# Second pass: the constant T added on POOL to the scaled x, in place of a matmul per token block

**Profiler page.** How to read it: one execution, slowest core, us unless ns; L and a number is a source line. 1 busy time by engine, 2 the same in 40 slices (tenths; PEclk the granted TensorE clock), 3 DMA queues, 4 the chain that set the end, 5 groups by cost and what they waited for, 6 DMA issues and landing times.

```text
span 1574.6 us, 27913 instructions
## 1 busy us (share of the span) xinstructions
PE 1533.5 (97%) x10008; PEld 1273.0 (81%) x10008; DVE 1239.1 (79%) x2321; ACT 936.7 (59%) x1580; POOL 901.4 (57%) x705
## 2 busy tenths in 40 slices
PE   6999999999999999999968999999999999999997
PEld 6677777777777777777546999999999999999997
DVE  6678888888888888888575777777777777777776
ACT  5666666666666666666443555555555555555554
POOL 0367777777777777777973444444444444444443
PEclk9999999999999999999977999999999999999999
DMA  9666666666666666665742899999999999999996
GB/s 356 219 213 205 220 211 224 211 218 216 211 224 209 225 211 217 214 217 181 261 173 100 312 417 418 419 421 422 421 420 421 420 422 421 423 420 421 420 421 251
DMA packets 94056, 473.42 MB, mean 301 GB/s; under 512 B 10320, under 2 KB 11360, under 8 KB 44768
## 3 DMA queue, kind: packets, MB, share of 16 engines
q1 hardware_dynamic: 93920, 471.65, 78.2%
HBM read 303.83 MB, written 167.77 MB: 299 GB/s over the span
## 4 chain that ended last, share of the span: by engine, by line
PE 94%; DVE 2%; POOL 2%; issue 1%; DMA 1%; ACT 1%; SPq 0%; POOLq 0%; DVEq 0%; ACTq 0%
PE ps L499 21%; PE ps L468 13%; PE ps L629 7%; PE ps L616 7%; PE ps L506 6%; PE ps L607 4%; PE ps L605 4%; PE ps L604 4%; PE ps L606 4%; PE ps L637 4%; PE ps L636 4%; PE ps L638 4%; PE ps L592 4%; PE ps L531 3%; PE ps L524 3%
## 5 line engine op out<-in xcount | busy, mean ns | idle before, releaser
L418 POOL TENSOR_TENSOR stage<-ring,r_bc 128x1024 f32<-128x1024 f32 x128 | 303.9, 2374 | 404.3 <-DVE ps L1033 398.5
L913 DVE BATCH_NORM_STATS2 bnst<-ring 128x6 f32<-128x512 f32 x512 | 316.1, 680 | 56.3 <-ACT ring L696 56.3
L499 PE MATMUL ps<-ring,ATs 128*128 128x512 f32 x768 | 354.0, 597 | 0.6 <-ACT soft L683 0.5
L1033 DVE TENSOR_TENSOR ps<-ps,stage 128x512 f32<-128x512 f32 x256 | 179.1, 700 | 156.9 <-PE ps L607 156.9
L1039 DVE TENSOR_TENSOR ring<-ps,ring 128x1024 f32<-128x1024 f32 x256 | 300.6, 1216 | 1.4 <-ACT ps L772 1.4
L696 ACT ACTIVATE ring<-ps 128x1024 f32<-128x1024 f32 x256 | 248.1, 1021 | 54.5 <-PE ps L468 53.9
L766 ACT ACTIVATE stage<-ps,Tcol,rstd 128x512 f32<-128x512 f32 x256 | 187.3, 779 | 131.0 <-PE ps L638 131.0
L468 PE MATMUL ps<-ident,stage 128*128 128x128 f32 x2048 | 246.8, 274 | 10.4 <-DMA stage<-in_x_dram 9.1
L772 ACT ACTIVATE ps<-ps 128x512 f32<-128x512 f32 x256 | 149.0, 582 | 171.5 <-DVE ps L1033 171.5
L468 PEld LDWEIGHTS ps<-ident,stage 128*128 128x128 f32 x2048 | 228.5, 141 | 12.5 <-issue 5.8
L499 PEld LDWEIGHTS ps<-ring,ATs 128*128 128x128 f32 x768 | 136.0, 190 | 124.0 <-issue 122.4
(11 more groups left out here) (147 smaller groups left out, 2717.5 us busy)
## 6 DMA issues: line engine op xcount, KB each, us to landing
stage<-in_x_dram SPq DMA_DIRECT2D x128, 1024.0 KB, 5.2
ring<-in_x_dram SPq DMA_DIRECT2D x128, 1024.0 KB, 13.5
out_dram<-ring SPq DMA_DIRECT2D x128, 1024.0 KB, 11.8
attn_spill<-attn SPq DMA_DIRECT2D x128, 256.0 KB, 2.2
attn<-attn_spill SPq DMA_DIRECT2D x128, 256.0 KB, 13.6
ring<-in_L_conv_Wq_dram SPq DMA_DIRECT2D x1, 1024.0 KB, 8.2
ring<-in_L_conv_Mk_dram SPq DMA_DIRECT2D x1, 256.0 KB, 5.1
ring<-in_L_conv_Mv_dram SPq DMA_DIRECT2D x1, 256.0 KB, 4.1
```

The lines of the kernel that those rows point to most:

```text
L418: pool.tensor_tensor(xr[:, i % 2, :, :], xt, r_bc[:, b % 2, :].unsqueeze(1).to_broadcast([P, 4, CC]), ALU.mult).then_inc(xr_ready, 1)
L499: pe.matmul(bank, ATs[:, par, c, :], ring[:, n % X_SLOTS, c * ST:(c + 1) * ST], start=(c == 0), stop=False, skip_group_check=True)
L913: ins = dve.bn_stats(bnst[:, s // SB % 2, c, s % SB, :], ring[:, s % X_SLOTS, c * ST:(c + 1) * ST])
```

**Old kernel.**

| | before |
|---|---|
| time, median of 3 | 1576.81 us |
| profiled execution, time / span | 1576.49 us / 1574.6 us |
| granted TensorE clock, mean | 0.985 |
| PE busy | 1533.5 us (97%) |
| DVE busy | 1239.1 us (79%) |
| ACT busy | 936.7 us (59%) |
| POOL busy | 901.4 us (57%) |
| DMA moved | 473.42 MB, mean 301 GB/s |
| chain that ended last | PE 94%, DVE 2%, POOL 2% |

**Task.**

```python
q = jnp.einsum('bhwc,dc->bhwd', x, Wq) + bq          # x here is gn(x)
attn = jnp.einsum('bnc,kc->bnk', q.reshape(b, h * w, c), Mk)
attn = jax.nn.softmax(attn, axis=1)
attn = attn / (EPS_L1 + attn.sum(axis=2, keepdims=True))
out = jnp.einsum('bnk,ck->bnc', attn, Mv) + bv
out = (out - mean) * jax.lax.rsqrt(var + EPS_BN) * gamma + beta   # over all tokens
out = out + gn(x)
y = x + where(out > 0, out, 0.2 * out)
```

**Patch.** PE's fourth matmul of each token block (neg_ones by Trow) goes, and POOL adds T, spread over all partitions in T_bc, to xr in a second operation in place. rstd and T are spread over the partitions by transposes of a column repeated 128 times, in place of a diagonal made on POOL and multiplied by ones, and of a two-row split of T. The helpers for these rows on POOL, DVE and ACT go.

```diff
@@ -132,14 +132,9 @@
         MvC = sb("MvC", [P, CH, K])
         MvS = sb("MvS", [P, CM, K])
         MvT2 = sb("MvT2", [P, CM, K])
-        rdiag = sb("rdiag", [P, CM, P])
+
         r_bc = sb("r_bc", [P, 2, CC])
-        Tpair = sb("Tpair", [P, 2, CM])
-        Trow_hi = sb("Trow_hi", [2, CC], F32R)
-
-        Trow = sb("Trow", [P, 2, CC], F32R)
-        neg_ones = sb("neg_ones", [P, P], F32R)
-        row_mask = sb("row_mask", [P, 1])
+        T_bc = sb("T_bc", [P, 2, CC])
 
         xs = stage[:, :, :].rearrange("p s (j c) -> p s j c", j=4)
         zs = stage[:, 0, :].rearrange("p (s c n) -> p s c n", s=2, c=CM)
...
@@ -397,17 +387,8 @@
             pool.wait_ge(bn_sbuf, 5)
             pool.tensor_tensor(guess[:, :], var_b[:, :], half_neg[:, :], ALU.pow).then_inc(bn_guess, 1)
 
-            def spread_rstd(b):
-
-                if b >= 1:
-                    pool.wait_ge(r_psum, b)
-                for c in range(CM):
-                    ins = pool.tensor_scalar(rdiag[:, c, :], ident[:, :], rstd[:, b, CM + c:CM + c + 1], 1.0, ALU.mult, ALU.mult)
-                ins.then_inc(rdiag_ready, 1)
-
-            pool.wait_ge(rstd_ready, B)
-            spread_rstd(0)
             for i in range(NS):
+
                 b = i // SB
                 pool.wait_ge(x2_loaded[i % X_SLOTS], loads(x2_loaded, i))
                 if i % SB == 0:
@@ -416,9 +397,12 @@
                     pool.wait_ge(tok_summed[1], i - 1)
                 xt = ring[:, i % X_SLOTS, :].rearrange("p (t c) -> p t c", t=4)[:, :, CC:C]
                 pool.tensor_tensor(xr[:, i % 2, :, :], xt, r_bc[:, b % 2, :].unsqueeze(1).to_broadcast([P, 4, CC]),
-                                   ALU.mult).then_inc(xr_ready, 1)
-                if i % SB == 0 and b + 1 < B:
-                    spread_rstd(b + 1)
+                                   ALU.mult).then_inc(xr_scaled, 1)
+                if i % SB == 0:
+                    pool.wait_ge(T_bc_ready, b + 1)
+                pool.wait_ge(xr_scaled, i + 1)
+                pool.tensor_tensor(xr[:, i % 2, :, :], xr[:, i % 2, :, :],
+                                   T_bc[:, b % 2, :].unsqueeze(1).to_broadcast([P, 4, CC]), ALU.add).then_inc(xr_ready, 1)
 
         @block.tensor
         def _(pe):
@@ -565,23 +549,35 @@
 
             def weights(b):
                 pe.wait_ge(MvS_ready, b + 1)
+
+                if b == 0:
+                    pe.wait_ge(r_bc_ready, 1)
+                else:
+                    pe.wait_ge(T_bc_ready, b)
                 for c in range(CM):
                     mm = pe.transpose(aux_b[:, c * P:(c + 1) * P], MvS[:, c, :], ident[:, :])
                 mm.then_inc(Wc_psum, 1)
 
-            def rows(b):
-
-                pe.wait_ge(rdiag_ready, b + 1)
-                pe.wait_ge(Wc_lo_ready, b + 1)
-                pe.matmul(aux_b[:, 0:CC], ones[:, :], rdiag[:, :, :].rearrange("p c n -> p (c n)"), start=True, stop=True)\
-                  .then_inc(r_psum, 1)
-
-            def constants(b):
-
-                pe.wait_ge(Tpair_ready, b + 1)
+            def spread_scale(b):
+
+                if b == 0:
+                    pe.wait_ge(rstd_ready, B)
+                else:
+                    pe.wait_ge(Wc_lo_ready, b + 1)
+                for c in range(CM):
+                    mm = pe.transpose(aux_b[:, CC + c * P:CC + (c + 1) * P], rstd[:, b, CM + c:CM + c + 1].to_broadcast([P, P]),
+                                      ident[:, :])
+                mm.then_inc(r_psum, 1)
+
+            def spread_constant(b):
+
+                if b == 0:
+                    pe.wait_ge(bn_self, 7)
+                    pe.wait_ge(Wc_lo_ready, 1)
                 pe.wait_ge(r_bc_ready, b + 1)
                 for c in range(CM):
-                    mm = pe.matmul(aux_b[0:2, c * P:(c + 1) * P], Tpair[:, :, c], ident[:, :], start=True, stop=True)
+                    mm = pe.transpose(aux_b[:, CC + c * P:CC + (c + 1) * P], Tcol[:, b, CM + c:CM + c + 1].to_broadcast([P, P]),
+                                      ident[:, :])
                 mm.then_inc(T_psum, 1)
 
             def turn_attn(i):
@@ -593,18 +589,14 @@
                 mm.then_inc(attnT_ready, 1)
 
             def token_side(i, h):
-                b = i // SB
                 if i >= 1:
                     pe.wait_ge(y_ready[h], i)
-                if i % SB == 0 and h == 0:
-                    pe.wait_ge(Trow_ready, b + 1)
                 for t in range(2):
                     tok = slice((2 * h + t) * P, (2 * h + t + 1) * P)
                     bank = half_b[:, h, 1, t, :]
                     pe.matmul(bank, attnT_hi[:, i % 3, tok], Wt_hi[:, :], start=(t == 0), stop=False, skip_group_check=True)
                     pe.matmul(bank, attnT_hi[:, i % 3, tok], Wt_lo[:, :], start=False, stop=False, skip_group_check=True)
-                    pe.matmul(bank, attnT_lo[:, i % 3, tok], Wt_hi[:, :], start=False, stop=False, skip_group_check=True)
-                    mm = pe.matmul(bank, neg_ones[:, :], Trow[:, b % 2, :], start=False, stop=(t == 1), skip_group_check=True)
+                    mm = pe.matmul(bank, attnT_lo[:, i % 3, tok], Wt_hi[:, :], start=False, stop=(t == 1), skip_group_check=True)
                 mm.then_inc(tok_filled[h], 1)
 
             def turn_back(i, h):
@@ -638,15 +630,14 @@
                     pe.matmul(q_b[:, c, :], W_lo, attnT_hi[:, i % 3, :], start=False, stop=True, skip_group_check=True)\
                       .then_inc(q_filled, 1)
 
+            spread_scale(0)
             token_weights()
             weights(0)
             turn_attn(0)
             pe.wait_ge(Wt_lo_ready, 1)
-            rows(0)
             turn_attn(1)
-            constants(0)
+            spread_constant(0)
             channel_side(0)
-            pe.wait_ge(neg_ones_ready, 1)
 
 
             for i in range(NS + 1):
@@ -665,9 +656,9 @@
                     if i % SB == 2:
                         weights(b + 1)
                     if i % SB == 3:
-                        rows(b + 1)
+                        spread_scale(b + 1)
                     if i % SB == 4:
-                        constants(b + 1)
+                        spread_constant(b + 1)
                 if i + 1 < NS:
                     channel_side(i + 1)
 
@@ -741,16 +732,18 @@
                 act.wait_ge(Wc_psum, b + 1)
                 act.activation(Wc_hi[:, b % 2, :], aux_b[:, 0:CC], ACT.Copy).then_inc(Wc_hi_ready, 1)
 
-            def copy_rows(b):
+            def copy_scale(b):
                 act.wait_ge(r_psum, b + 1)
                 if b >= 2:
 
+                    act.wait_ge(xr_scaled, SB * (b - 1))
+                act.activation(r_bc[:, b % 2, :], aux_b[:, CC:2 * CC], ACT.Copy).then_inc(r_bc_ready, 1)
+
+            def copy_constant(b):
+                act.wait_ge(T_psum, b + 1)
+                if b >= 2:
                     act.wait_ge(xr_ready, SB * (b - 1))
-                act.activation(r_bc[:, b % 2, :], aux_b[:, 0:CC], ACT.Copy).then_inc(r_bc_ready, 1)
-
-            def copy_constants(b):
-                act.wait_ge(T_psum, b + 1)
-                act.activation(Trow_hi[:, :], aux_b[0:2, 0:CC], ACT.Copy).then_inc(Trow_hi_ready, 1)
+                act.activation(T_bc[:, b % 2, :], aux_b[:, CC:2 * CC], ACT.Copy).then_inc(T_bc_ready, 1)
 
             def copy_attnT(i):
                 act.wait_ge(attnT_ready, i + 1)
@@ -771,17 +764,13 @@
                 act.wait_ge(tok_summed[h], i + 1)
                 act.activation(bank, bank, ACT.Prelu, alpha=LEAK).then_inc(tok_leaky[h], 1)
 
+            copy_scale(0)
             act.wait_ge(Wt_psum, 1)
             act.activation(Wt_hi[:, :], q_b[:, 0, 0:CC], ACT.Copy).then_inc(Wt_hi_ready, 1)
             copy_weights(0)
             copy_attnT(0)
-            copy_rows(0)
             copy_attnT(1)
-            copy_constants(0)
-            act.wait_ge(row_mask_ready, 1)
-            act.activation(Trow[:, :, :].rearrange("p b c -> p (b c)"), row_mask[:, :].to_broadcast([P, 2 * CC]), ACT.Identity,
-                           scale=0.0).then_inc(Trow_zeroed, 1)
-            act.activation(neg_ones[:, :], row_mask[:, :].to_broadcast([P, P]), ACT.Identity, scale=-1.0).then_inc(neg_ones_ready, 1)
+            copy_constant(0)
             evict(0, 0)
             evict(0, 1)
             for i in range(NS + 1):
@@ -796,9 +785,9 @@
                     if i % SB == 2:
                         copy_weights(b + 1)
                     if i % SB == 3:
-                        copy_rows(b + 1)
+                        copy_scale(b + 1)
                     if i % SB == 4:
-                        copy_constants(b + 1)
+                        copy_constant(b + 1)
                 if i + 1 < NS:
                     evict(i + 1, 0)
                     evict(i + 1, 1)
@@ -1008,19 +997,6 @@
                 dve.wait_ge(Wc_hi_ready, b + 1)
                 dve.tensor_tensor(Wc_lo[:, b % 2, :], aux_b[:, 0:CC], Wc_hi[:, b % 2, :], ALU.subtract).then_inc(Wc_lo_ready, 1)
 
```

(23 more changed lines are left out.)

**Outcome.** The kernel needs nearly the same time, 0.42% less.

The changed kernel takes 1571.08 us (median of 6 runs, 1569.32 to 1572.99), the kernel before 1577.58 us (median of 6, 1576.37 to 1578.58). The ratio is 0.9958, with a 95% interval of 0.9947 to 0.9969: faster by 0.4%, 6.5 us. The forecast was 1552 us. The profiled execution took 1569.32 us, at a span of 1567.6 us; before it was 1576.49 us at 1574.6 us, so 7.0 us of span are to be found.

A forecast was written before the change was run, and what follows sets the result against it. The prediction took PE and DMA both as close to their limit in the second pass, with DMA limiting the gain. Its sum, 850 + 25 + 664 + 12 = 1551 us, led to a forecast of 1552 us, range 1533 to 1574 us.

The forecast's parts named there:

- PE bounds the tile before: Second pass, 1000 to 1200 us: PE busy throughout, 5.56 us per tile, with DMA also close to its limit at 421 GB/s.
- each of the four matmuls taken off a tile costs 0.11 us: Second pass on PE: removing four matmuls saves 0.45 us per tile, so PE could go at 5.1 us.
- POOL fits under PE with two operations of 2.37 us: Second pass: POOL busy about 4.75 us per tile, with two waits about 4.95 us, under PE's 5.1 us.
- The way to the other side: Second pass: shared traffic slows POOL or DVE past 3 us; 5.7 us tile, about 1595 us; slower by over 0.2%: 0.10.
- DMA won't give what the engines save in the middle of the pass: Mid second pass: 2.36 MB per tile at 421 GB/s take 5.6 us, so the engines' 58 us isn't won.
- The pass ends at 850 + 25 + 282/425 + 12 us: End of the second pass: 282/425 = 664 us, so it ends at 1551 us, some 24 us earlier.
- a full rate of 425 GB/s: Second pass after its first 25 us: estimated DMA rate, at which 282 MB take 664 us.
- the head: Start of the second pass, from 850 us: a first 25 us in which about 6 MB move.
- The tail's 12 us: End of the second pass: the last tile's compute and store take about 12 us.
- PE runs ahead, so that DMA stays full to the end, and wins at both ends: Second pass: PE uses tiles loaded in advance; gains come in the first 50 us (227 GB/s) and the end (382 GB/s).

**Why the prediction was wrong in size and right in direction.**

The main cause of the outcome: in the second pass the engines of the changed kernel can do a tile in 5.08 us, but once the DMA queue is full a tile gets through it only every 5.70 us, and the kernel before, held by PE, was already at 5.61 us. Without the attention loads (31 MB) the changed kernel took 1512.9 us and the kernel before, with the same loads left out, 1577.8 us, so the change is worth 65 us where DMA has room, and 6.5 us where it hasn't.

The forecast was 1552 us, some 24 us less than before, and the gain was 6.5 us. The time lies within the range given (1533 to 1574 us), near its upper end.

*PE bounds the tile before, and each of the four matmuls taken off a tile costs 0.11 us, not its 0.28 us of busy time.* Right. With the attention loads left out, the kernel before didn't get faster (ratio 1.0007), so PE held it. With only the T matmuls left out of the kernel before, a tile went from 5.61 to 5.17 us while the queue had room: 0.445 us for the four, where 0.45 was forecast and the busy times would have said 1.13 us. With the spreading of rstd and T changed too, it took 5.08 us: another 0.09 us per tile, 0.7 us per image, which the prediction called well under 1 us. Only the reading of the tile itself was coarse: 200 us over 36 whole tiles gave 5.56 us, and the distance between stores gives 5.61 us.

*POOL fits under PE with two operations of 2.37 us.* Right. The second took 2.40 us, and leaving it out of the changed kernel gave 1570.1 against 1571.1 us. The way to the other side, POOL's operation or DVE beside it slowed to more than 3 us, did not come about. One operation of DVE was slowed, once per image and off the path: the scaling of the next image's weights (MvS), from 0.42 to 1.69 us.

*DMA won't give what the engines save in the middle of the pass, where a tile hardly gets shorter.* Right, and it went further: from the 41st to the 113th store a tile took 5.70 us, against 5.61 us before. The 2.36 MB of a tile at 423 GB/s would be 5.58 us, so the mean rate doesn't give the 5.70 us. The trace's records of landings show what goes with it: each transfer lands in 16 parts, and the 16th came a median 2.9 us after the first from 950 to 1000 us and 14.1 us after it from 1400 to 1500 us, the 15th only 7.2 us. So the parts don't keep step and one seems to fall behind the rest, while the mean rate also counts what the faster parts move ahead of it; a transfer counts as landed with its last part. That the last part sets the 5.70 us is argued from these figures; no run tests it. In the kernel before, too, the 16th part falls behind, from 3.3 to 11.1 us, and the landing time of a store grows from 8.3 to 16.7 us, as it must if DMA needs 5.70 us for a tile that PE asks for every 5.61 us. Leaving out every second attention load, 15.7 MB, took 38.4 us off the changed kernel, where 423 GB/s make it 37.1 us and the 5.70 us per tile 37.9 us.

*The pass ends at 850 + 25 + 282/425 + 12 us: a head of 25 us in which 6 MB move, then 282 MB at a full rate of 425 GB/s, then 12 us for the last tile's compute and store.* This step failed. The form of the sum holds and its terms were mis-sized, the head above all. Stretches of 10 us of the changed kernel (PE, PE's weight loads, DVE, ACT, POOL, granted clock, DMA share, GB/s):

```profile
850.00:860.00 10.00, 9.84 (x57) 8.83 (x56) 3.74 (x5) 4.90 (x8) 7.09 (x3) 0.79 0.01 2
860.00:870.00 10.00, 10.00 (x79) 9.49 (x78) 9.79 (x13) 6.58 (x11) 8.49 (x4) 1.00 0.50 182
870.00:880.00 10.00, 10.00 (x78) 9.49 (x78) 8.48 (x11) 6.68 (x12) 9.84 (x5) 1.00 0.78 275
880.00:890.00 10.00, 10.00 (x78) 9.48 (x77) 8.57 (x10) 6.31 (x11) 9.46 (x5) 1.00 0.87 287
890.00:900.00 10.00, 10.00 (x78) 9.48 (x77) 8.55 (x10) 6.29 (x11) 9.55 (x5) 1.00 1.03 423
```

DMA runs at its full rate from 890 us, not from 875 (its queue is full later still, from about 1005 us). The first store goes out at 862 us, and the first x load of the loop, that of tile 12, comes only with the fifth store, at 883 us, since the ring holds twelve tiles that were loaded before. By 890 us 7.5 MB had moved, not the 6 MB of the sum: the extra 1.5 MB are worth 3.5 us, so the head cost 15 - 3.5 = 11.5 us more. That could have been read from the stretch of 850 to 900 us of the kernel before: at 227 GB/s it moved 11.4 MB, which the full rate moves in 27 us, so 23 us were lost there, and the sum allowed for 11. The rate was not 425 GB/s but 422, the mean of the stretches from 890 to 1540 us: 282 MB take 668 in place of 664 us. 1551 + 11.5 + 4 = 1566.5 us, beside a measured span of 1567.6 us. The sum ends where the span ends; the time of the profiled execution is 1.7 us longer, and the median of the six runs is another 1.8 us longer, while the forecast added only 1 us to the sum. The tail's 12 us was about right in size: after 1540 us the changed kernel moved 2.8 + 2.06 + 1.65 MB, by stretches of 10, 10 and 15 us, in 27.6 us; the full rate takes 15.4 us, so 12.2 us are lost. With the last parts of transfers landing 14 us behind the first ones there, it is not shown that they are lost to the last tile's compute and store, as the sum had it.

*PE runs ahead, so that DMA stays full to the end, and wins at both ends.* PE does run ahead, but the lead doesn't last. Between the profiled executions, by SyncE's timelines: the first store comes 1.5 us later (862.20 against 860.69 us); by the fifth the changed kernel is 1.0 us ahead, by the 25th 11.3 us, by the 41st 13.2 us. Then the queue is full, the tile takes 5.70 us against 5.61 us, and at the 113th store the lead is 6.5 us. At the end it is 7.0 us. So what is left of the change is the lead of the first 120 us less what the full queue takes back. The kernel before wasted nearly the same head and tail, so an absolute sum with a head 11.5 us too short turned straight into gain that wasn't there. A difference of two sums, each with its own head, would have shown it.

The 1.5 us lost at the first store go with the granted clock: from 850 to 860 us it was 0.79 of full after the change, as above, and 0.99 before. In the 10 us ahead of it both kernels had 0.50, the lower level, and PE was busy for 3.3 us in the changed one and 5.8 us in the one before; the changed kernel's first eight transposes of x in the pass took 1.71 us, 0.21 us each, against 1.02 us before. That the order of the new transposes keeps PE quieter there was read from the two traces and not tested by a run.

On the ceiling itself, the Trainium skill, in "Perfetto Trace Analysis", under "Roofline", says that a single active core of trn2 is bounded by its 16 DMA engines at about 435 GB/s in all. This kernel's highest steady rate agrees: 423 GB/s, 97% of that figure, and no version here held more than 424.

**What to carry to other kernels.**

When the busiest engine is relieved, work out at once what the next resource allows per tile, in its own unit: here bytes per tile over the highest rate seen, 5.58 us, against 5.61 us by the distance between stores. Where they are that close, a mean rate doesn't decide. Look at the landing time through the pass: one that grows, as from 8.3 to 16.7 us here, says that DMA already gets more than it can carry and that the queue hides it. The gain is then only in the stretches where that resource has room, and it is priced as a difference between two sums, with the head and tail of before read in slices of 10 us. To see a hidden gain, take the new limit away in both versions: if the pair then differs by the full amount, the step was sound and waits for fewer bytes.

**What the runs showed of the hardware that wasn't expected.**

- A DMA busy share of 1.0 doesn't say that DMA sets the pace. From 1000 to 1200 us the kernel before without the attention loads showed 1.00 at 375 GB/s, the changed one without them 1.01 at 413 GB/s, and the changed kernel 1.02 at 423; the first two were held by PE. What told them apart was the time to land, 6.6, 8.2 and 21.8 us for a store, and SyncE's issues growing from 0.34 us to some 2 us. The Trainium skill says in "Perfetto Trace Analysis", under "Identifying the Most-Contended Engine", to judge DMA by HBM utilization and not by occupancy, as the 16 engines make occupancy misleading. These runs agree on the occupancy; the rate alone doesn't settle it either, as the kernel before, held by PE, ran at 421 GB/s beside the changed one's 423.
- A mean rate of 423 GB/s is not what a tile gets. A full queue took 5.70 us for the 2.36 MB of a tile, 414 GB/s, while the last of a transfer's 16 parts fell behind from 2.9 to 14.1 us after the first. With the attention loads left out of either kernel it stayed between 2.4 and 3.6 us.
- POOL and DVE side by side did not slow each other, but for one operation. With POOL busy 187 of 200 us, its operations took 2.38 and 2.40 us, and DVE's two that work on PSUM took 0.70 and 1.22 us, as with POOL at 87 of 200 us. But the scaling of MvS, in which DVE reads and writes no PSUM, took four times as long. Second pass, first before, then after:

```profile
L1004 DVE TENSOR_TENSOR MvS<-MvC,coef 128x256 f32<-128x256 f32 x15 | 6.2, 416 | 0.0
```

```profile
L993 DVE TENSOR_TENSOR MvS<-MvC,coef 128x256 f32<-128x256 f32 x15 | 25.3, 1687 | 0.0
```

In the changed kernel each of the 15 began some 1 us into POOL's in-place add and ended 0.28 us after it; in the kernel before, and with the add left out (0.42 us again), nothing ran on POOL beside it.
